# A four-layer graph kernel: other places for the eigensolver's matmuls, narrower reflection matmuls, wider share matmuls, transposes behind the scores

## What was changed

The diff has five parts. The reflections' two matmuls stream `2 * (at + 1)` and `at` columns, with `at` going from 63 to 2, where they streamed 128 and 64; the second contracts over `at` rows. The columns before the counts, the points and the first narrowing go from 14600, 1800 and 13300 to 13800, 3450 and 12700. Each share matmul streams 132 columns where it streamed 4; the next one overwrites the columns that aren't used. The transposes of the normalized x stand behind all scores, where they stood between the last three, and ScalarE copies the low scores first. GpSimd's scaling of the head vectors stands in layer 1.

```diff
-SETUP_COLS = 14600
-POINT_COLS = 1800
-PASS_COLS = (13300, 13300, 13300)
+SETUP_COLS = 13800
+POINT_COLS = 3450
+PASS_COLS = (12700, 13300, 13300)
...
+            chain(g.tensor_scalar(E.APAD[:, :, :], E.APAD[:, :, :], 0.8, None, ALU.mult))
...
-                    mm(E7[:, 0:2 * N], x, hh.MI[0:at, :], start=True, stop=True).then_inc(S.ax_ps, 1)
-                    mm(E6[:, N:2 * N], ident[0:N, at - 1:at].to_broadcast([N, P]), hh.M[0:N, :],
+                    own_and_unit = hh.MI[0:at, :].rearrange("p (h n) -> p h n", h=2)[:, :, 0:at + 1]
+                    products = E7[:, 0:2 * N].rearrange("p (h n) -> p h n", h=2)[:, :, 0:at + 1]
+                    mm(products, x, own_and_unit, start=True, stop=True).then_inc(S.ax_ps, 1)
+                    mm(E6[:, N:N + at], ident[0:at, at - 1:at].to_broadcast([at, P]), hh.M[0:at, 0:at],
                        start=True, stop=True).then_inc(S.rows_ps, 1)
...
-            g.tensor_scalar(APAD[:, :, :], APAD[:, :, :], 0.8, None, ALU.mult).then_inc(heads_sb, 1)
...
-                    last = mm(ps[:, 5, t * HEADS:(t + 1) * HEADS], UHT[:, t * P:(t + 1) * P], W2c[:, 0:HEADS],
+                    last = mm(ps[:, 5, t * HEADS:(t + 1) * HEADS + P], UHT[:, t * P:(t + 1) * P], W2c[:, 0:HEADS + P],
                               start=True, stop=True)
...
                 scores(b)
-                if b == GB - 3:
-                    transposed(0, SLOTS[b % len(SLOTS)])
-                if b == GB - 2:
-                    transposed(1, SLOTS[b % len(SLOTS)])
+            for h in range(2):
+                transposed(h, SLOTS[(GB - 3 + h) % len(SLOTS)])
...
+            act.wait_ge(score_ps, GB)
+            a(ESL[:, :], ps[ROWS:2 * ROWS, 4, :], ACT.Copy).then_inc(low_score_sb, 1)
             for h in range(2):
                 act.wait_ge(xv_ps, h + 1)
                 bank = SLOTS[(GB - 3 + h) % len(SLOTS)]
                 a(XRT[:, :, h * HN:(h + 1) * HN], ps[:, bank:bank + 2, :], ACT.Copy).then_inc(xv_sb, 1)
-            act.wait_ge(score_ps, GB)
-            a(ESL[:, :], ps[ROWS:2 * ROWS, 4, :], ACT.Copy).then_inc(low_score_sb, 1)
```

More of the change, by code:

```diff
@@ L1665, in _ @@
                                 b2s[:, k:k + 1, :].to_broadcast([P, HALF, D]), ALU.add).then_inc(biased_sb, 1)
-            g.tensor_scalar(APAD[:, :, :], APAD[:, :, :], 0.8, None, ALU.mult).then_inc(heads_sb, 1)
             g.memset(AQ[:, :, :, :], 0.0).then_inc(heads_sb, 1)
+            g.tensor_copy(AHL[:, :, :], APAD[:, :, :]).then_inc(heads_sb, 1)
             pool.wait_ge(heads_sb, 2)
-            g.tensor_copy(AHL[:, :, :], APAD[:, :, :]).then_inc(heads_sb, 1)
-            pool.wait_ge(heads_sb, 3)
             high, low = slice(ROWS - HEADS, ROWS), slice(2 * ROWS - HEADS, 2 * ROWS)
@@ L1802, in scores @@
                 if b == 0:
-                    pe.wait_ge(heads_sb, 4)
+                    pe.wait_ge(heads_sb, 3)
                 col0 = ROWS - HEADS - HEADS * b
```

## The computation

```python
# layer 0: two adjacency products, then LSTMs over windows of 1 to 4 nodes   x = LN(x + L0(x))
# layer 1: h = relu(A h W) twice, then A h W3, with A = adj * adj             x = LN(x + L1(x))
# layer 2: spectral transform; U is the same for all graphs
deg = jnp.sum(A, axis=0) + jnp.sum(A, axis=1) - jnp.diagonal(A)
L_norm = d_inv_sqrt[:, None] * (jnp.diag(deg) - A) * d_inv_sqrt[None, :]
_, U = jnp.linalg.eigh(L_norm)                     # 64 x 64
h = jax.nn.relu(jnp.einsum('mn,bnd->bmd', U.T, x) @ W1 + b1)
x = LN(x + jnp.einsum('nm,bmd->bnd', U, h @ W2 + b2))
# layer 3: attention over 512 edges, 4 heads
e = jnp.einsum('behd,hd->beh', leaky_relu(Xq[:, src] + Xq[:, dst], 0.2), a) + log(adj[src, dst])
attn = segment_softmax(e, src)
Y = segment_sum(attn * Xv[:, dst], src)
x = LN(x + Y @ W_out.T)
```

## The kernel as it stood

| | |
|---|---|
| time, median of 3 runs | 526.17 us (523.97 to 526.23) |
| profiled execution, its own time | 524.35 us |
| its span, slowest core (0) | 522.6 us |
| spans of all cores | 514.2 to 522.6 us |
| granted TensorE clock, mean of each core | 0.954 to 0.970 |
| busy, TensorE (PE) | 484.2 us, 93% |
| busy, VectorE (DVE) | 416.2 us, 80% |
| busy, ScalarE (ACT) | 183.2 us, 35% |
| busy, GpSimd (POOL) | 178.0 us, 34% |

### One profiled run, no edit

One profiled execution on the slowest core, in us unless ns is written; L12 is line 12 of the kernel. 1 busy time (PEld: TensorE's weight loads), 2 busy tenths in 40 slices (PEclk: granted clock), 3 DMA queues, 4 the chain that ended last, 5 costly groups with the idle time before them and its releaser, 6 DMA issues. The chain is left out here.

```text
span 522.6 us, 8561 instructions; the slowest of 8 cores (514.2 to 522.6 us)
## 1 busy us (share of the span) xinstructions
PE 484.2 (93%) x2231; PEld 357.0 (68%) x2233; DVE 416.2 (80%) x2951; ACT 183.2 (35%) x403; POOL 178.0 (34%) x257
## 2 busy tenths in 40 slices
PE   4598999999999979999989989999999969998995
PEld 3357878888899868788666564444887748776573
DVE  3576898889788766787789899799999847674995
ACT  1325444132422222321364331121114727563345
POOL 2406634142433332323443160000000547800994
PEclk9799999999999989999989989999999979798998
DMA  7997200000000000000000000000000002500002
GB/s 165 308 330 238 82 1 2 1 2 1 2 1 1 2 1 1 1 2 1 1 2 0 3 0 1 1 1 1 1 1 2 0 1 39 83 1 0 1 2 80
DMA packets 12528, 17.75 MB, mean 34 GB/s; under 512 B 3008, under 2 KB 9664, under 8 KB 12480
## 3 DMA queue, kind: packets, MB, share of 16 engines
q1 hardware_dynamic: 9072, 14.58, 9.1%
q0 software_dynamic: 1664, 1.57, 1.9%
q10 hardware_dynamic: 1744, 1.07, 0.9%
HBM read 14.59 MB, written 1.05 MB: 30 GB/s over the span
## 5 line engine op out<-in xcount | busy, mean ns | idle before, releaser
L560 PE MATMUL ps<-arena,lstm_weights 128*128 128x256 f32 (+2 forms) x768 | 160.9, 362 | 3.6 <-POOL arena L435 3.5
L560 PEld LDWEIGHTS ps<-arena,lstm_weights 128*128 128x128 f32 x768 | 131.4, 194 | 17.9 <-POOL arena L435 4.0
L918 ACT ACTIVATE arena<-ps,w_bias 128x256 f32<-128x256 f32 (+2 forms) x126 | 46.5, 446 | 104.3 <-PE ps L560 103.0
L560 PE MATMUL ps<-arena,w 128*128 128x512 f32 x128 | 55.6, 594 | 0.0
L1152 DVE TENSOR_SCALAR ps<-ps 128x1 int32<-128x1 int32 x62 | 10.3, 166 | 49.1 <-PE ps L508 48.8
L560 PEld LDWEIGHTS ps<-arena,w 128*128 128x128 f32 x128 | 24.1, 190 | 29.9 <-issue 29.9
L843 ACT ACTIVATE arena<-ps 128x1024 f32<-128x1024 f32 x18 | 18.4, 1020 | 65.6 <-PE ps L560 65.6
L424 POOL TENSOR_TENSOR arena<-arena 128x256 f32<-128x256 f32 (+2 forms) x18 | 11.6, 643 | 86.2 <-ACT arena L918 86.0
L1315 DVE RECIPROCAL rc<-pivot 128x24 f32<-128x24 f32 x124 | 37.6, 303 | 0.0
L1642 POOL TENSOR_TENSOR b_pro_low<-b_srcT,b_at_low 128x512 fp32r<-128x512 f32 x24 | 24.2, 1042 | 30.3 <-DVE b_at_low L2097 29.3
L446 POOL TENSOR_SCALAR neg_mean<-row_sums 128x4 f32<-128x4 f32 x4 | 0.9, 234 | 97.0 <-ACT x L853 97.0
(11 more groups left out here) (462 smaller groups left out, 1091.7 us busy)
## 6 DMA issues: line engine op xcount, KB each, us to landing
lstm_weights<-in_WihT SPq DMA_DIRECT2D x4, 1024.0 KB, 14.0
lstm_weights<-in_WhhT SPq DMA_DIRECT2D x3, 1024.0 KB, 19.4
w<-in_L_W SPq DMA_DIRECT2D x1, 2048.0 KB, 19.4
w<-in_L_W SPq DMA_DIRECT2D x1, 1024.0 KB, 23.1
out<-lstm_weights SPq DMA_DIRECT2D x4, 256.0 KB, 2.2
x<-in_x ACTq DMA_DIRECT2D x2, 256.0 KB, 5.3
x<-in_x SPq DMA_DIRECT2D x2, 256.0 KB, 7.1
w_g<-in_Wg ACTq DMA_DIRECT2D x2, 256.0 KB, 9.0
```

Source lines behind the costliest of these rows:

```text
L560: ins = nc.tensor.matmul(out, lhsT, rhs, **flags)
L918: return a(GATE[:, (LSTM + u) % SLOTS, q, 0:n], gate_ps(LSTM + u, q, n), func, bias=bias[:, b:b + 1])
```

## Timing with the edit

Faster: a run takes 3.5% less time than it did.

| | before | after |
|---|---|---|
| time, median of 4 runs | 525.62 us | 507.5 us |
| ratio, 95% interval | | 0.965 (0.961 to 0.969) |
| profiled execution, its own time | 524.35 us | 505.87 us |
| its span, slowest core | 522.6 us (core 0) | 504.1 us (core 2) |
| spans of all cores | 514.2 to 522.6 us | 497.7 to 504.1 us |

The kernel became 18.1 us faster, more than twice the 8.5 us that were forecast, and the time lies outside the range.

A forecast was written before the change was run, and what follows sets the result against it. TensorE was taken to bound the kernel in all stages the change touches. Terms 3.5 + 2.2 + 2.9 + 1.6 made about 10 us, taken as 8.5 for later waits: 517.7 us, range 513 to 523.

The forecast's parts named there:

- Reflections: Reflections' two matmuls: fewer streamed columns shorten each of 62 reflections by 0.07 us, 4.5 us at most, counted as 3.5.
- Points: Before the points: other work fills TensorE's 2.6 us wait, of which some 2.2 us stay won.
- my term for the scores: Scores: transposes leave the path and fill TensorE's 2.01 us wait, 1.9 us; 1 more because no gap precedes a clock fall.
- Transposes: Transposes moved behind the scores: 1.9 us off the path to the last score plus 1 for the clock, 2.9 together.
- Shares: Share matmuls: wider passes cost 0.3 to 0.6 us and may keep the clock up; 60%, worth 1.6 us net.
- Discount: Whole kernel: the sum of about 10 us taken as 8.5, for what later waits take back.
- The rival: Other stages: clock falls for two or three stretches, VectorE late for later passes, all given back, near 529 us; slower: 0.06.

## Review

### Why the prediction was wrong

The direction was right and the amount was not: forecast were 8.5 us, measured 18.1. In the main the missing time is two things that the forecast priced too low or not at all: a pause between two neighbouring TensorE matmuls with different contraction sizes, and the granted clock of TensorE, behind the eigensolver's points and behind very short passes. Against its terms the reflections gave 3.2 us more, the points 2.9 and the shares 2.8; nothing of the 1.5 us for later waits was lost to waits, and 0.7 came back behind the last count.

**Reflections: forecast 3.5 us, measured 6.7.** This step failed: the forecast put the second matmul's row count at nothing. I priced the fewer columns, by the difference between passes of 128 and of 4 columns, and with columns alone cut the 12th to the 60th reflection did get 2.9 us shorter. What I passed over is the other half of the same line of the diff: the second matmul contracts over as many rows as the first (63 down to 2, one fewer at each reflection) instead of 64. Once the first has 32 rows or less, the old pair takes 0.78 us instead of 0.58 until TensorE's next work. With that row count alone changed the same stretch got 5.0 us shorter, nothing of it ahead of the 32nd reflection and 0.19 us at each one behind it; with 33 rows instead it got no shorter at all. The Trainium skill, TensorEngine Tiling (Array Packing), Key Properties, says: "Changing tiling mode (not just tile) drains the TensorE", and its Available Configurations have 128, 64 and 32 rows. The trace agrees as far as it goes, with 0.2 us more for a pair in the 32 and the 64 class than for a pair in one class; that the pause is such a drain no run here shows. The trace of before had it: I read a reflection at 37 rows, and five reflections later the row would have shown 0.42 us between the starts of the two matmuls instead of 0.32. Rows and columns overlap, 5.0 and 2.9 alone but 6.4 together, since shorter streams also shorten the pause.

**Points: forecast 2.2 us, measured 5.1 from the last reflection to the last count.** This step failed too, by a term that was left out. The wait of 2.6 us was filled as forecast, with 250 columns on top, and that was sized right: with the old places and no fall of the clock (the row count alone changed) the stretch took 107.5 us, with the new places 105.4 or 105.5, so about 2.0 us less. The other 3.1 us are the clock. Right behind the wait every core of the kernel before had a stretch of 10 us at a granted clock of 0.74 to 0.84. With the new places alone the clock there was 1.00 on all 8 cores and the time ratio 0.989 (0.981 to 0.997). The same reasoning stood in my term for the scores, where I did count a fall after a gap; I didn't ask it here. What makes the clock fall there stays open in part: with the row count alone the wait of 2.6 us still stood, and the clock behind it was 1.00 on all six cores at the higher clock. Filling the wait took the fall away, but so did an edit that left the wait as it was.

**Transposes: forecast 2.9 us, right in size when moved alone.** Then first to last score got 1.5 us shorter (forecast 1.9) and last score to last gather of the softmax 1.3 us (forecast 1, for a fall of the clock after TensorE's gap), and TensorE's wait at the exponentials went from 2.01 to 0.24 us. The second part doesn't hang on the gap alone: with only the share matmuls widened the gap of 2.0 us stayed, and still the fall behind it was gone on seven of eight cores, 1.5 us shorter there. In the whole change the two together gave that once, 1.3 us.

**Shares: forecast 1.6 us as 60% of a likely gain, measured about 4, and 1.5 more behind the exponentials.** Wider passes of the share matmuls alone took the stretch from the first to the last score from 28.0 to 24.6 us on all 8 cores, and 0.8 us off the one before it. The mechanism was as said, 4-column passes and then a clock of 0.50. The size was off on two sides: I cut it to 60% for a chance that came true, and the wider passes cost 0.12 us, not 0.3 to 0.6.

**Discount: 10 us cut to 8.5 for later waits.** No later wait took anything back. On core 0 VectorE's waits for TensorE's reflection matmuls fell from 48.8 to 34.9 us, so both engines moved forward together, and TensorE's wait near the end of the eigensolver stayed at 2.1 us. What came back is 0.7 us between the last count and the first share.

**The rival, that narrower reflections and moved places let the clock fall elsewhere and give all back, near 529 us.** It didn't come: the median clock of the dies rose from 0.957 and 0.960 to 0.974. The falls that remain are in the reflections, right behind them, at the start of layer 2, and at the kernel's end.

GpSimd's moved scaling was not tried alone; before the change GpSimd waited 2.4 us for ScalarE right behind it, and after it still 2.4 us.

The main cause of the 18 us is that TensorE, which was busy nearly throughout, lost fewer microseconds to pauses between matmuls of different row classes, to waits and to a lower clock. By stages of the cores' medians, 6.7 us came in the reflections, of which the row count was the larger part (5.0 us alone), 5.1 in the counts and points, of them 3.1 by the clock, 6.0 from the shares to the last score, and 1.3 behind it; the stages between gave back under 1 us.

### What to carry to other kernels

Look at TensorE matmuls in pairs: here one with a contraction of up to 32 rows beside one of 33 to 64 cost 0.2 us more than a pair of the same class, and cutting the larger one's rows to the smaller class took that away. (Padding the smaller one wasn't tried.) When a wait on TensorE is filled, look at the stretch behind it too, at the clock that the windows show there, and not at the wait alone; and give that term a chance and not a certainty, since the same wait was followed by a fall in one kernel and by none in another. When a diff line changes two sizes, price both, and read the trace on both sides of the size where the forecast could turn.

### What the runs showed of the hardware

- The pause sits between 32 and 33 rows. From the start of the pair to the next work, 33 rows beside 64 took 0.58 us and 32 beside 64 took 0.78; 29 beside 33 took 0.78, and 26 beside 26 took 0.58. Only 31 of the 62 reflections had the 0.2 us.
- A reflection matmul whose moving operand has two runs of `at + 1` columns with a gap between is cheaper than the whole 128 columns in one run: 0.28 us to the next matmul at 2 x 38 columns, against 0.32. Against one run of as many columns it wasn't tried.
- Sixteen passes of 132 columns took 2.07 us, of 4 columns 1.95: the columns hardly counted, but the clock behind them was 1.00 in the one case and 0.50 in the other, with TensorE busy throughout in both.
- The same wait of 2.0 us in the same program was followed by a clock of 0.56 on one core and by 1.00 on another; the same wait of 2.6 us before the points was followed by a fall on all cores of the kernel before, and by none on the six cores at the higher clock with the row count alone changed. Stages come in steps for that: 3.9 or 5.5 us behind the exponentials, 68.6, 70.2 or 71.7 from the points to the last count at the same columns. An edit can so gain or lose 1.6 or 3.1 us in a stage that it doesn't touch, as the row count alone did between the points and the last count.
